# Two of seven key places multiplied on GpSimd a group early, two score chunks on TensorE instead of three, and two reorderings on ScalarE and TensorE

## The chip, the cores and the metric

The kernel runs on one core of a Trainium2 chip. The metric is the device time of one execution in microseconds. Times of the kernel before: 274.39 us median of three runs (274.38 to 275.56).

## The reference, cut to what matters

The input is `x` of shape (16, 512, 128) in float32. With `xn = layernorm(x)` the output is `x + attention(xn) + experts(xn)`.

```python
q, k, v = xn @ w_q + b_q, xn @ w_k + b_k, xn @ w_v + b_v     # 16 heads of 8
idx = arange(512)[:, None] + (arange(7) - 3)[None, :]         # a window of 7 neighbours
scores = einsum('bhsd,bhskd->bhsk', q, k[:, :, idx]) / sqrt(8) # -inf outside of the sequence
out = einsum('bhsk,bhskd->bhsd', softmax(scores), v[:, :, idx])
attention = out @ w_o + b_o

logits = xn @ Wg.T + bg                                       # 8 experts
gates, top = top_k(logits, 2); gates = softmax(gates)
h = gelu(einsum('nd,erd->enr', xn, W1))                       # rank 64, erf form
experts = sum_over_top(gates * 2 * einsum('enr,edr->ned', h, W2))
```

## The kernel before, in words

The 8192 tokens are laid out as 128 partitions with 64 consecutive tokens each. They are worked through in 8 groups (`GROUPS`) of 8 positions, and a group in two halves `h` of 4 positions, so that a half is one tile of 128 partitions by 512 numbers. A token's window reaches over neighbouring positions of the same partition; keys, values and queries of all positions lie in one buffer `KV`, in which later groups reuse the places of earlier ones. The places of the first two groups' queries (the first 16 positions of `KV`) are written once, read into `qbank`, and never used again.

Every engine has an order written out by hand: a prologue, then `body(t)` for t = 1 to 7, and an end. Semaphores join the engines. `body(t)` handles the attention scores of group t, and beside them parts of groups t-1 to t+3:

- VectorE: `products(t, h)` (L857) multiplies the query half by the keys at all 7 places of the window, 128x3584 numbers. The query is read from the PSUM bank `qbank[h]`, the keys from `KV`. Between the two halves `low_part` (L805) makes the low part of the normalised, transposed input of group t+2. `scores(t)` (L864) sums half 1's products over the 8 numbers of a head: 3584 numbers give 448 scores. Half 0's scores are summed by TensorE, in three chunks of 128 scores (`TURNED`), and by VectorE for what is left over, `scores_left` (L871): 64 scores out of 512 numbers. Then come the softmax of both halves (with one row statistic of a later group between its steps up to t = 3), `weighted(t, 0)` (L915), `choose(t + 2)` (top two experts), and `weighted(t, 1)`.
- TensorE: `attention_out(t-1, 1)` (L1174) sums the weighted values of the half over the window, `project_out` (L1194) applies w_o, `scores_T(t)` (L1114) turns and sums three chunks of half 0's products, 8 transposes each, `scores(t)` (L1122) turns them back after ScalarE has copied them, `gates_T(t+1)` (L1170) turns the gates, `project(t+2)` (L1070) makes q, k, v and the logits of group t+2, `experts_out(t, h)` (L1133), `hidden(t+1)` (L1157) in 8 chunks with `attention_out(t, 0)` ahead of the last two, and `transposes(t+3)` (L1055).
- ScalarE: copies out of PSUM, the exponentials, the normalisation of group t+3 (L517) and the Gelu of the hidden chunks (L578). TensorE's fourth hidden chunk (`hidden`, i = 3) reuses the bank of the first and so waits for the first Gelu. Exponential and Gelu need different function tables, so that each body has two table loads.
- GpSimd: `gated(t, 0)` (L459, 4 multiplies of 128x512), `weigh(t+1)` (the gates), `gated(t, 1)`, `result(t-1, h)` (L424, the addition to `X`), and for t up to 3 `scale_group(t+4)` (L377). It reads the gates spread over the partitions.
- SyncE: `store(n-2)` waits for `result(n-2, 1)`; behind it in the same queue `spread_out(n)` writes the turned gates to DRAM and reads them back spread over the partitions. `gated(n, 0)` waits for these reads, and at the top of GpSimd's body for the choice of the group t+1.

Dependences that matter here: `products(t, 1)` waits for the end of `attention_out(t-1, 1)`, which reads the same buffer; `attention_out(t, h)` waits for `weighted(t, h)`; `low_part(t+2)` waits for ScalarE's copy of the high part (`transposed_in`, L534), which follows the exponential of the gates (`gate_exp`, L613).

Of the kernel before, what the change touches and what calls it, by code (L numbers as in the profile page):

```python
# [36 lines left out]
TURNED = 3  # L37
TAIL = HALF * WH - TURNED * P
# [20 lines left out]
EARLY = 5  # L59
VAR_STEPS = 5  # L60
# [32 lines left out]
def attention_and_experts(nc, x, w_proj, b_proj, w1, wo, bo, w2, const, out):  # L93
# [6 lines left out]
    with ExitStack() as ctx:  # L100
# [38 lines left out]
        scT = sb("scT", [P, TURNED * P])  # L139
# [19 lines left out]


# [96 lines left out]
        s_qk = sem("s_qk")  # L257
        s_scT = sem("s_scT")
# [27 lines left out]
        def windows(place, first):  # L286

            a = KV[:, bass.ds(first + place, HALF), :]
            return bass.AP(a.tensor, a.offset, [list(a.ap[0]), [DIM, WINDOW], [1, HD]])

# [75 lines left out]
        def _(pool):  # L366
# [94 lines left out]

            def body(t):
                pool.wait_ge(s_top, TOP_STEPS * min(t + 2, GROUPS))
                if t == 1:
                    weigh(t + 1)
                gated(t, 0)
                if t > 1 and active(t + 1):
                    weigh(t + 1)
                gated(t, 1)
                for h in range(2):  # L470
                    result(t - 1, h)
                if active(t + 4):
                    scale_group(t + 4)
# [27 lines left out]
        def _(act):  # L501
# [52 lines left out]
            def group_in(n, positions=range(GROUP)):  # L554

                for j in positions:
                    act.wait_ge(s_qkv, projected(n, j))
                    if j == 0 and past(n, 3):
                        act.wait_ge(s_pv, 2 * n - 4)
                        act.wait_ge(s_qk, 2 * n - 4)  # L560
                    v = KV[:, bass.ds(n * GROUP + (V0 + REACH + j), 1), :]
# [53 lines left out]
            def scores_in(t):  # L615
                act.wait_ge(s_scT, t + 1)
                act.activation(scT[:], chain[0][:, 0:TURNED * P], ACT.Copy).then_inc(s_scT_sb, 1)

# [11 lines left out]
            def body(t, odd):  # L630
                if active(t + 1):
                    gate_exp(t + 1)
                if active(t + 2):
                    transposed_in(t + 2, odd)
# [4 lines left out]
                if active(t + 1):  # L639
                    gates_in(t + 1)  # L640
                if active(t + 2):
                    group_in(t + 2, range(0, 5))
                elif t + 2 == GROUPS:
                    halo_end_in()
                exponentials(t, 0)
# [65 lines left out]
        def _(dve):  # L711
# [128 lines left out]
            def products(t, h):  # L840
# [12 lines left out]
                if past(t, 1):  # L853
                    dve.wait_ge(s_oT, 2 * t + h - 1)
                slot = t * GROUP + h * HALF
                dve.wait_ge(s_q, 2 * t + h + 1)
                nc.vector.tensor_tensor(  # L857
                    prod[h][:], spread(qbank[h][:, 0:1], [0, WINDOW], [1, HD]), windows(K0, slot),
                    ALU.mult).then_inc(s_qk, 1)

            def scores(t):

                dve.wait_ge(s_qk, 2 * t + 2)
                nc.vector.tensor_reduce(qbank[1][:, 0:HALF * WH],  # L864
                                        spread(prod[1][:, 0, 0:1], [HEAD_DIM, HALF * WH], [1, HEAD_DIM]),
                                        AX, ALU.add).then_inc(s_score[1], 1)

            def scores_left(t):

                dve.wait_ge(s_score[0], t + 1)  # L870
                nc.vector.tensor_reduce(qbank[0][:, TURNED * P:HALF * WH],  # L871
                                        spread(prod[0][:, TURNED * P * HEAD_DIM // HD, TURNED * P * HEAD_DIM % HD:],
                                               [HEAD_DIM, TAIL], [1, HEAD_DIM]),
                                        AX, ALU.add).then_inc(s_score_left, 1)
# [165 lines left out]
        def _(pe):  # L1040
# [61 lines left out]
            def scores_T(t):  # L1102


                pe.wait_ge(s_qk, 2 * t + 1)
# [4 lines left out]
                for c in range(TURNED):  # L1110
                    for d in range(HEAD_DIM):
                        p = bass.AP(prod[0][:].tensor, c * P * HEAD_DIM + d,
                                    [list(prod[0][:].ap[0]), [HEAD_DIM, P]])
                        last = nc.tensor.matmul(chain[0][:, c * P:(c + 1) * P], p, ident,  # L1114
                                                is_transpose=True, start=d == 0, stop=d == HEAD_DIM - 1)
                last.then_inc(s_scT, 1)

            def scores(t):

                pe.wait_ge(s_scT_sb, t + 1)  # L1120
                for c in range(TURNED):
# [77 lines left out]
            def body(t, odd):  # L1199
# [139 lines left out]
```

## Time and profile before

| | |
|---|---|
| median of the runs | 274.39 us |
| profiled execution | 276.83 us |
| its span | 273.8 us |
| granted TensorE clock | 0.998 |
| busy: TensorE / VectorE / ScalarE / GpSimd | 255.9 / 257.4 / 167.7 / 144.7 us |

The span is what the trace covers; the profiled execution's own time is 3.0 us longer. The busy times are sums over the whole span. Several engines near full use do not by themselves say which of them sets the end; that is read from the chain of waits, which goes back from the last instruction to what released each one.

### The profile page before, as it was taken

The page shows a single profiled execution, that of the slowest core. Times are in us where ns is not written, and L with a number is a line of the kernel's source. Part 1 is how long each engine was busy: PE and PEld are TensorE (multiplying, and loading weights), DVE is VectorE, ACT ScalarE, POOL GpSimd, SP SyncE. Part 2 cuts the span into 40 slices and gives each one's busy share as a digit, 9 for nine tenths or more (in the row PEclk, how much of TensorE's full clock was granted, in tenths as well). Part 3 has the DMA queues.
Part 4 walks back from the last instruction along what each step waited for, and adds up shares of the span by engine and source line. Part 5 has one row for each costly group of instructions (what it writes and reads, how often), then busy time and mean ns, then how long its engine had stood idle before and what let it go on. Part 6 is the DMA issues. An engine that isn't in the chain of part 4 may idle for free.

```text
span 273.8 us, 5169 instructions
## 1 busy us (share of the span) xinstructions
PE 255.9 (93%) x1856; PEld 235.7 (86%) x1856; DVE 257.4 (94%) x510; ACT 167.7 (61%) x444; POOL 144.7 (53%) x174
## 2 busy tenths in 40 slices
PE   2989887898999999999999999999999999799985
PEld 2577776787999889988999899988998999699975
DVE  4969999999999999999999999998999999999993
ACT  1299987685469676768469656957563743544111
POOL 2633309902797379557954868036921695079100
PEclk9999999999999999999999999999999999999999
DMA  7755393001912670287026700491039302670102
GB/s 220 210 154 154 118 210 63 2 0 62 221 33 84 159 150 0 83 166 142 0 85 155 153 0 19 128 226 20 1 111 204 76 4 81 155 155 2 77 0 77
DMA packets 13399, 27.12 MB, mean 99 GB/s; under 512 B 1079, under 2 KB 2750, under 8 KB 13374
## 3 DMA queue, kind: packets, MB, share of 16 engines
q1 hardware_dynamic: 12940, 26.15, 38.0%
q10 hardware_dynamic: 434, 0.65, 0.7%
q8 instruction: 14, 0.23, 0.4%
q14 instruction: 11, 0.09, 0.1%
HBM read 22.34 MB, written 4.46 MB: 98 GB/s over the span
## 4 chain that ended last, share of the span: by engine, by line
PE 70%; DVE 17%; ACT 9%; DMA 1%; issue 1%; ACTq 0%; DVEq 0%
PE chain L1174 17%; PE ybank L1133 14%; PE front L1157 9%; PE front L1070 7%; PE chain L1114 5%; DVE qbank L864 4%; PE ybank L1194 3%; PE chain L1157 3%; DVE prod L857 3%; DVE prod L915 3%; PE chain L1070 3%; PE front L1055 2%; ACT hid L578 2%; DMA const_sb<-in_const_dram 1%; DVE qbank L900 1%; DVE smax L894 1%
## 5 line engine op out<-in xcount | busy, mean ns | idle before, releaser
L459 POOL TENSOR_TENSOR hid<-hid,spread_gates 128x512 f32<-128x512 f32 x64 | 80.1, 1285 | 46.4 <-DMA spread_gates<-gates_dram 35.0
L857 DVE TENSOR_TENSOR prod<-qbank,KV 128x3584 f32<-128x3584 f32 x16 | 62.2, 3886 | 1.0 <-PE chain L1174 0.9
L915 DVE TENSOR_TENSOR prod<-qbank,KV 128x3584 f32<-128x3584 f32 (+2 forms) x19 | 62.1, 3292 | 0.0
L1133 PEld LDWEIGHTS ybank<-w_sb,hid 128*128 128x128 f32 x512 | 59.7, 192 | 0.7
L1133 PE MATMUL ybank<-w_sb,hid 128*128 128x128 f32 x512 | 59.7, 275 | 0.0
L1174 PE MATMUL chain<-const_sb,prod 128*128 128x128 f32 x413 | 47.8, 273 | 2.3 <-DVE prod L915 1.6
L1174 PEld LDWEIGHTS chain<-const_sb,prod 128*128 128x128 f32 x413 | 45.7, 141 | 4.3 <-issue 1.8
L578 ACT ACTIVATE hid<-front 128x512 f32<-128x512 f32 x48 | 27.3, 593 | 7.6 <-PE front L1157 5.4
L864 DVE TENSOR_REDUCE qbank<-prod 128x448 f32<-128x3584 f32 x8 | 31.1, 3894 | 0.2
L1114 PE MATMUL chain<-const_sb,prod 128*128 128x128 f32 x192 | 22.8, 275 | 0.0
L601 ACT ACTIVATE qbank<-qbank 128x448 f32<-128x448 f32 x16 | 8.4, 528 | 23.0 <-DVE qbank L900 22.6
L414 POOL TENSOR_TENSOR group_rstd<-group_rstd,const_sb 128x8 f32<-128x8 f32 (+1 forms) x6 | 8.6, 1432 | 26.0 <-DVE group_rstd L745 26.0
L1114 PEld LDWEIGHTS chain<-const_sb,prod 128*128 128x128 f32 x192 | 22.2, 193 | 0.1
L1157 PE MATMUL front<-x_hi,w_lo 128*128 128x512 f32 x48 | 20.7, 432 | 1.6 <-ACT logit L568 1.0
L1070 PE MATMUL front<-wp_lo,x_hi 128*128 128x392 f32 x48 | 17.1, 357 | 2.6 <-DVE x_lo L805 1.7
L562 ACT ACTIVATE KV<-front 128x256 f32<-128x256 f32 x48 | 18.7, 390 | 1.4 <-PE front L1070 1.4
L517 ACT ACTIVATE xn<-X,group_shift,group_rstd 128x127 f32<-128x127 f32 x48 | 19.1, 513 | 0.0
L1157 PE MATMUL front<-x_lo,w_hi 128*128 128x512 f32 x48 | 19.0, 395 | 0.0
L1157 PE MATMUL front<-x_hi,w_hi 128*128 128x512 f32 x48 | 18.9, 394 | 0.0
L607 ACT ACTIVATE oT_sb<-chain 128x512 f32<-128x512 f32 x14 | 8.4, 598 | 15.7 <-PE chain L1174 15.7
L424 POOL TENSOR_TENSOR X<-X,oT_sb 128x512 f32<-128x512 f32 x14 | 17.7, 1286 | 0.0
L1070 PE MATMUL front<-wp_hi,x_lo 128*128 128x392 f32 x48 | 16.4, 342 | 0.0
(154 smaller groups left out, 505.6 us busy)
## 6 DMA issues: line engine op xcount, KB each, us to landing
spread_gates<-gates_dram SPq DMA_DIRECT2D x32, 512.0 KB, 8.8
X<-in_x_dram SPq DMA_DIRECT2D x7, 512.0 KB, 3.6
out_dram<-X SPq DMA_DIRECT2D x7, 512.0 KB, 2.8
X<-in_x_dram SPq DMA_DIRECT2D x2, 256.0 KB, 4.4
out_dram<-X SPq DMA_DIRECT2D x2, 256.0 KB, 2.0
prod<-in_x_dram SPq DMA_DIRECT2D x2, 168.0 KB, 4.9
prod<-in_w_dram ACTq DMA_DIRECT2D x1, 256.0 KB, 5.7
w_sb<-in_w_dram SPq DMA_DIRECT2D x1, 256.0 KB, 3.8
```

Of the source, the lines that this page charges most:

```text
L459: nc.gpsimd.tensor_tensor(hid[:, i, :], hid[:, i, :], spread_gates[:, m, h * HD:(h + 1) * HD], ALU.mult).then_inc(s_hidg, 1)
L517: last = act.activation(xn[:, j, 0:FREE], X[:, bass.ds(n * GROUP + j, 1), 0:FREE], ACT.Identity, bias=shift[:, j:j + 1], scale=rstd[:, j:j ...
L562: act.activation(spread(v, [(K0 - V0) * DIM, 2], [1, DIM]), rounds[j % 3][:, 0:2 * DIM].rearrange("p (c n) -> p c n", c=2), ACT.Copy)
L578: act.activation(hid[:, i, :], rounds[i % 3][:], ACT.Gelu).then_inc(s_hid, 1)
L857: nc.vector.tensor_tensor(prod[h][:], spread(qbank[h][:, 0:1], [0, WINDOW], [1, HD]), windows(K0, slot), ALU.mult).then_inc(s_qk, 1)
L864: nc.vector.tensor_reduce(qbank[1][:, 0:HALF * WH], spread(prod[1][:, 0, 0:1], [HEAD_DIM, HALF * WH], [1, HEAD_DIM]), AX, ALU.add).then_in ...
L915: return nc.vector.tensor_tensor(spread(prod[h][:, 0, first * DIM:first * DIM + 1], [HD, WINDOW], [HEAD_DIM, pairs], [1, HEAD_DIM]), sprea ...
L1070: last = nc.tensor.matmul(bank[:, 0:width], a, b[:, 0:width], start=i == 0, stop=i == 2)
L1114: last = nc.tensor.matmul(chain[0][:, c * P:(c + 1) * P], p, ident, is_transpose=True, start=d == 0, stop=d == HEAD_DIM - 1)
L1133: last = nc.tensor.matmul(ybank[h][:, j * DIM:(j + 1) * DIM], hid[:, h * CHUNKS + m, j * P:(j + 1) * P], w2_sb[:, m, :], start=False, stop ...
L1157: last = nc.tensor.matmul(rounds[i % 3][:], a[:, m * P:(m + 1) * P], c[:, h * HALF:(h + 1) * HALF, :], start=a is w1_lo, stop=a is w1_hi a ...
L1174: last = nc.tensor.matmul(bank[:, j * P:(j + 1) * P], prod[h][:, k, j * DIM:(j + 1) * DIM], ident, is_transpose=True, start=k == 0, stop=k ...
```

## The change

Four edits. For groups 2 to 7, GpSimd forms the products of both halves at the first 2 of the 7 places of the window (`AHEAD = 2`, two multiplies of 128x1024), one body early, behind the results and ahead of `scale_group`, into the 16 dead places of `KV`. VectorE forms the other 5 places (128x2560), and sums half 1 in two instructions, one for each buffer. For these groups TensorE turns two chunks of half 0 in place of three, the first of them from GpSimd's products, and `scores_left` on VectorE grows from 64 scores to 192. On ScalarE `transposed_in(t+2)` stands ahead of `gate_exp(t+1)`, and `gates_in(t+1)` behind the first five positions of `group_in(t+2)`. On TensorE `gates_T(t+1)` stands behind `project(t+2)`.

```diff
-TURNED = 3
+TURNED = (3, 3, 2, 2, 2, 2, 2, 2)
+AHEAD = 2
+AHEAD_FROM = 2
@@ GpSimd
+            def products_ahead(n):
+                pool.wait_ge(s_qkv_sb, projected(n, GROUP - 1))
+                for h in range(2):
+                    if n == AHEAD_FROM:
+                        pool.wait_ge(s_q, 4)
+                    elif h == 0:
+                        pool.wait_ge(s_scT, n)
+                    else:
+                        pool.wait_ge(s_score[1], n)
+                    slot = n * GROUP + h * HALF
+                    nc.gpsimd.tensor_tensor(ahead[h][:], spread(KV[:, slot, 0:1], [0, AHEAD], [1, HD]),
+                                            spread(windows(K0, slot), [DIM, AHEAD], [1, HD]),
+                                            ALU.mult).then_inc(s_ahead, 1)
@@ GpSimd, body(t)
                 for h in range(2):
                     result(t - 1, h)
+                if AHEAD_FROM <= t + 1 < GROUPS:
+                    products_ahead(t + 1)
                 if active(t + 4):
                     scale_group(t + 4)
@@ ScalarE, body(t)
+                if active(t + 2):
+                    transposed_in(t + 2, odd)
                 if active(t + 1):
                     gate_exp(t + 1)
-                if active(t + 2):
-                    transposed_in(t + 2, odd)
...
-                if active(t + 1):
-                    gates_in(t + 1)
                 if active(t + 2):
                     group_in(t + 2, range(0, 5))
                 elif t + 2 == GROUPS:
                     halo_end_in()
+                if active(t + 1):
+                    gates_in(t + 1)
@@ VectorE, products and scores
+                k = by_pool(t)
                 nc.vector.tensor_tensor(
-                    prod[h][:], spread(qbank[h][:, 0:1], [0, WINDOW], [1, HD]), windows(K0, slot),
-                    ALU.mult).then_inc(s_qk, 1)
+                    prod[h][:, k:WINDOW, :], spread(qbank[h][:, 0:1], [0, WINDOW - k], [1, HD]),
+                    spread(windows(K0, slot + k), [DIM, WINDOW - k], [1, HD]), ALU.mult).then_inc(s_qk, 1)
...
+                if n:
+                    dve.wait_ge(s_ahead, aheads(t, 1))
+                    last = nc.vector.tensor_reduce(qbank[1][:, 0:n],
+                                                   spread(ahead[1][:, 0, 0:1], [HEAD_DIM, n], [1, HEAD_DIM]),
+                                                   AX, ALU.add)
@@ TensorE, scores_T and body(t)
+                early = by_pool(t) * HW // P
+                if early:
+                    pe.wait_ge(s_ahead, aheads(t, 0))
+                for c in range(TURNED[t]):
+                    if c == early:
+                        pe.wait_ge(s_qk, 2 * t + 1)
+                    src = ahead[0] if c < early else prod[0]
...
+                if active(v):
+                    project(v, odd)
                 if active(u):
                     gates_T(u)
-                if active(v):
-                    project(v, odd)
```

How TensorE's rows in the body of t = 2 move. Before, from the sum of the attention of group 1 (L1174) over the output projection, the turned score chunks (L1114), and the turned gates (L1170) to the projection of group 4 (L1070):

```order
L1174 MATMUL chain<-const_sb,prod 128x128 x28
L1194 MATMUL ybank<-w_out,oT_sb 128x128 x4
L1114 MATMUL chain<-const_sb,prod 128x128 x24
L1194 MATMUL ybank<-w_out,oT_sb 128x128 x4
L1122 MATMUL qbank<-const_sb,scT 128x128 x3
L1170 MATMUL chain<-const_sb,gates 128x128
L1070 MATMUL front<-wp_lo,x_hi 128x392
```

The same place in the changed kernel, whose line numbers differ (L1222, L1242, L1160, L1170, L1112 are the five functions in the order above, L1218 is the turning of the gates, L1178 the start of the experts' output):

```order
L1222 MATMUL chain<-const_sb,prod 128x128 x28
L1242 MATMUL ybank<-w_out,oT_sb 128x128 x4
L1160 MATMUL chain<-const_sb,KV 128x128 x8
L1160 MATMUL chain<-const_sb,prod 128x128 x8
L1242 MATMUL ybank<-w_out,oT_sb 128x128 x4
L1170 MATMUL qbank<-const_sb,scT 128x128 x2
L1112 MATMUL front<-wp_lo,x_hi 128x392
...
L1112 MATMUL front<-wp_hi,x_hi 128x392
L1218 MATMUL chain<-const_sb,gates 128x128
L1178 MATMUL ybank<-bias_r,ones_r 128x512
```

16 transposes stand where 24 stood, half of them from GpSimd's products, two chunks are turned back in place of three, and the gates stand behind all 24 matrix products of the projection.

VectorE in the body of t = 2, before: the multiplies (L857), the low part (L805), the sums (L864, L871), a row statistic and the first maximum of the softmax:

```order
L857 TENSOR_TENSOR prod<-qbank,KV 128x3584
L805 TENSOR_TENSOR x_lo<-front,x_hi 128x512 x2
L857 TENSOR_TENSOR prod<-qbank,KV 128x3584
L864 TENSOR_REDUCE qbank<-prod 128x448
L871 TENSOR_REDUCE qbank<-prod 128x64
L728 BN_STATS group_st<-X 128x6
L894 TENSOR_REDUCE smax<-qbank 128x64
```

And in the changed kernel, where L891 multiplies, L899 and L904 sum half 1, and L913 sums what is left of half 0:

```order
L891 TENSOR_TENSOR prod<-qbank,KV 128x2560
L838 TENSOR_TENSOR x_lo<-front,x_hi 128x512 x2
L891 TENSOR_TENSOR prod<-qbank,KV 128x2560
L899 TENSOR_REDUCE qbank<-prod 128x320
L904 TENSOR_REDUCE qbank<-KV 128x128
L913 TENSOR_REDUCE qbank<-prod 128x192
L761 BN_STATS group_st<-X 128x6
L936 TENSOR_REDUCE smax<-qbank 128x64
```

Both multiplies are shorter by 1024 numbers, the left-over sum is longer by 1024 (a score is the sum of 8), and one instruction is added.

## Rows read from the trace of the kernel before

**Rows 1.** The page: busy time, share of the span and instructions of each engine.
```profile
PE 255.9 (93%) x1856; PEld 235.7 (86%) x1856; DVE 257.4 (94%) x510; ACT 167.7 (61%) x444; POOL 144.7 (53%) x174
```
**Rows 2.** The chain that ended last: start us, us, what; bodies 2 and 3.
```profile
100.79 0.89 PE ybank L1194 x8
...
105.60 0.33 PE chain L1170
...
130.97 0.89 PE ybank L1194 x8
131.87 2.67 PE chain L1114 x24
...
135.43 0.33 PE qbank L1122 x3
...
139.11 1.08 PE front L1070 x6
...
149.90 1.40 PE front L1157 x6
...
160.92 0.89 PE ybank L1194 x8
```
**Rows 3.** The same chain, last two bodies.
```profile
219.48 3.90 DVE prod L857
223.41 3.90 DVE qbank L864
...
237.58 3.25 PE chain L1174 x28
...
245.38 3.90 DVE prod L857
```
**Rows 4.** VectorE in order of time: start us, us, line, operation.
```profile
126.06 3.88 DVE L857 TENSOR_TENSOR prod<-qbank,KV 128x3584 f32<-128x3584 f32 x1
129.86 1.28 DVE L805 TENSOR_TENSOR x_lo<-front,x_hi 128x512 fp32r<-128x512 f32 x2
131.06 3.88 DVE L857 TENSOR_TENSOR prod<-qbank,KV 128x3584 f32<-128x3584 f32 x1
134.98 3.90 DVE L864 TENSOR_REDUCE qbank<-prod 128x448 f32<-128x3584 f32 x1
138.78 0.68 DVE L871 TENSOR_REDUCE qbank<-prod 128x64 f32<-128x512 f32 x1
...
155.88 3.88 DVE L857 TENSOR_TENSOR prod<-qbank,KV 128x3584 f32<-128x3584 f32 x1
...
205.00 3.88 DVE L915 TENSOR_TENSOR prod<-qbank,KV 128x3584 f32<-128x3584 f32 x1
```
**Rows 5.** ScalarE in order of time, body 3; in brackets idle before and its releaser.
```profile
127.66 1.28 ACT L613 ACT_TABLE_LOAD   x1
...
129.07 1.06 ACT L534 ACTIVATE x_hi<-front 128x512 fp32r<-128x512 f32 x2
...
142.40 0.53 ACT L601 ACTIVATE qbank<-qbank 128x448 f32<-128x448 f32 x1 [0.39 <-DVE qbank L900]
...
147.00 1.28 ACT L578 ACT_TABLE_LOAD   x1
148.54 1.30 ACT L578 ACTIVATE hid<-front 128x512 f32<-128x512 f32 x2 [0.25 <-PE front L1157]
```
**Rows 6.** GpSimd in order of time, bodies 3 and 4.
```profile
124.76 5.02 POOL L459 TENSOR_TENSOR hid<-hid,spread_gates 128x512 f32<-128x512 f32 x4 [3.35 <-DMA spread_gates<-gates_dram]
...
137.99 2.56 POOL L424 TENSOR_TENSOR X<-X,oT_sb 128x512 f32<-128x512 f32 x2
147.13 0.21 POOL L377 TENSOR_TENSOR group_mean<-group_st 128x8 f32<-128x8 f32 x1 [6.57 <-ACT xn L517]
...
151.02 0.20 POOL L407 TENSOR_TENSOR group_shift<-group_mean,group_rstd 128x8 f32<-128x8 f32 x1
152.38 5.02 POOL L459 TENSOR_TENSOR hid<-hid,spread_gates 128x512 f32<-128x512 f32 x4 [1.16 <-DMA spread_gates<-gates_dram]
```

More of the change, by code:

```diff
@@ L36 @@
 HW = HALF * HEADS
-TURNED = 3
-TAIL = HALF * WH - TURNED * P
+TURNED = (3, 3, 2, 2, 2, 2, 2, 2)
 CHUNKS = EXPERTS * RANK // P
@@ L138, in attention_and_experts @@
         ssum = [sb(f"ssum{h}", [P, HW]) for h in range(2)]
-        scT = sb("scT", [P, TURNED * P])
+        scT = sb("scT", [P, max(TURNED) * P])
         oT_sb = [sb(f"oT_sb{h}", [P, HD]) for h in range(2)]
@@ L158, in attention_and_experts @@
         gates_dram = nc.dram_tensor("gates_dram", (EXPERTS, GROUP * P), f32, kind="Internal").ap()
+        ahead = [KV[:, AHEAD * HALF * h:AHEAD * HALF * (h + 1), :].rearrange("p (k j) n -> p k (j n)", k=AHEAD)
+                 for h in range(2)]
         early_at = [0, 0]
@@ L257, in attention_and_experts @@
         s_qk = sem("s_qk")
+        s_ahead = sem("s_ahead")
         s_scT = sem("s_scT")
@@ L289, in windows, with by_pool, aheads @@
             return bass.AP(a.tensor, a.offset, [list(a.ap[0]), [DIM, WINDOW], [1, HD]])
+        def by_pool(t):
+            return AHEAD if t >= AHEAD_FROM else 0
+        def aheads(t, h):
+            return 2 * (t - AHEAD_FROM) + h + 1
         def spread(a, *dims):
@@ L560, in group_in @@
                         act.wait_ge(s_qk, 2 * n - 4)
+                        if by_pool(n - 3):
+                            act.wait_ge(s_ahead, aheads(n - 3, 1))
                     v = KV[:, bass.ds(n * GROUP + (V0 + REACH + j), 1), :]
@@ L616, in scores_in @@
                 act.wait_ge(s_scT, t + 1)
-                act.activation(scT[:], chain[0][:, 0:TURNED * P], ACT.Copy).then_inc(s_scT_sb, 1)
+                n = TURNED[t] * P
+                act.activation(scT[:, 0:n], chain[0][:, 0:n], ACT.Copy).then_inc(s_scT_sb, 1)
             def halo_end_in():
@@ L1102, in scores_T @@
             def scores_T(t):
-                pe.wait_ge(s_qk, 2 * t + 1)
                 if past(t, 1):
@@ L1109, in scores_T @@
                     pe.wait_ge(s_gT_sb, 1)
-                for c in range(TURNED):
+                early = by_pool(t) * HW // P
[5 more added lines that the diff above has]
+                    src = ahead[0] if c < early else prod[0]
+                    first = src[:, c * P // HW:c * P // HW + 1, 0:1]
                     for d in range(HEAD_DIM):
-                        p = bass.AP(prod[0][:].tensor, c * P * HEAD_DIM + d,
-                                    [list(prod[0][:].ap[0]), [HEAD_DIM, P]])
+                        p = bass.AP(first.tensor, first.offset + d, [list(first.ap[0]), [HEAD_DIM, P]])
                         last = nc.tensor.matmul(chain[0][:, c * P:(c + 1) * P], p, ident,
@@ L1120, in scores @@
                 pe.wait_ge(s_scT_sb, t + 1)
-                for c in range(TURNED):
+                if TURNED[t] * P <= by_pool(t) * HW:
+                    pe.wait_ge(s_qk, 2 * t + 1)
+                for c in range(TURNED[t]):
                     last = nc.tensor.transpose(qbank[0][:, c * P:(c + 1) * P], scT[:, c * P:(c + 1) * P], ident)
```

15 lines of the change are left out of this document (9 added, 6 removed).

## The prediction

> **What bounds the kernel now.** I read the page's busy times first, then the chain of waits, then the engines in order of time around one middle body.
>
> The busy times show two engines near full use, TensorE 255.9 us and VectorE 257.4 us of 273.8, and GpSimd with room at 144.7 [rows 1]. That doesn't say which sets the end. The chain does. Until 219 us it runs through TensorE alone, piece behind piece, and there only what TensorE does is worth anything directly. As the mark of a body I take the start of the first output projection, which is the end of `attention_out(t-1, 1)`: 100.79, 130.97 and 160.92 us for t = 2, 3, 4, so body 2 lasts 30.18 us and body 3 29.95; two more bodies repeat the pattern [rows 2]. From 219.48 us the chain is on VectorE: in bodies 6 and 7 it goes from `products(t, 1)` over the sum (223.41) and the softmax to the weighted values, back to TensorE's sum at 237.58, and to the next `products(t, 1)` at 245.38 [rows 3].
>
> VectorE is nearly as long. Its `products(t, 0)` starts at 126.06 and at 155.88, 29.82 us apart [rows 4], against TensorE's 29.95. A change that shortened TensorE alone would gain 0.1 us a body.
>
> **The change, part by part.**
>
> *TensorE, bodies 2 to 7.* 24 transposes take 2.67 us [rows 2], so eight fewer save 0.89. Three chunks turned back take 0.33 (at 135.43) [rows 2], so one fewer saves 0.11. Sum 1.00 us a body, and a middle body would take 28.95. It reads its first chunk from another SBUF buffer, which I cost at nothing; that buffer was filled a body earlier.
>
> *VectorE, bodies 2 to 7.* Start to start, a multiply of 3584 numbers costs 3.80 (126.06 to 129.86), the sum of 3584 also 3.80 (134.98 to 138.78), and two multiplies of 512 numbers cost 1.20 together (129.86 to 131.06), so one costs 0.60 [rows 4]. The line through 512 and 3584 is (3.80 - 0.60) / 3072 = 1.042 ns a number, or 1.07 us for 1024. A multiply of 2560 then costs 2.73; bounds are 2.71 (in proportion to 3.80) and 3.80 (nothing saved). The two multiplies save 2.14. Half 1's sum is 2.73 for 2560 numbers plus 1.13 for 1024, 3.86 in place of 3.80: 0.06 lost. The left-over sum grows by 1.07. The net saving is 1.01 us, and 29.82 becomes 28.81. Both engines fall by the same amount, which is why this can pay at all.
>
> Where VectorE saves matters. `products(t, 0)` gets 1.07 shorter ahead of TensorE's release of `products(t, 1)`; behind that release, -1.07 + 0.06 + 1.07 leaves 0.06 more. Before, VectorE came to `products(3, 1)` at 131.06, TensorE had released it at 130.97 [rows 2, 4]. Now VectorE is there first and waits some tenths for TensorE, in every body. From that release to the end of the weighting VectorE needs 155.88 - 131.06 = 24.82, now 24.88 [rows 4]; with 3.06 for TensorE's sum this round trip is about 28.0 and leaves TensorE's 28.95 in charge.
>
> *ScalarE's round trip.* A second one is tighter. From `products(3, 1)` at 131.06 to the second exponential at 142.40 are 11.34 us; from there to the end of the table load for Gelu (147.00 + 1.28) 5.88; the first Gelu takes 0.65 (half of 1.30) [rows 4, 5]. That is 17.87, plus 0.06 now, and TensorE's fourth hidden chunk waits for it. In the chain that chunk starts at 149.90 and the body ends at 160.92, 11.02 later [rows 2]. With about 0.1 of semaphores the round trip is 29.05, against TensorE's 28.95: a stall of 0.1 us in the bodies that normalise a later group (2, 3 and 4). Before, 0.9 us of slack lay there (148.98 against 149.90).
>
> *Gates behind the projection.* In body 2 the turning of the gates stands in the chain with 0.33 us [rows 2], waiting for GpSimd; body 2 was 0.23 longer than body 3. Behind the projection the gates are long ready, so 0.23 comes back once. In the other bodies it overlaps its neighbour and gains nothing. The turned gates reach ScalarE some 3.5 us later, but SyncE can't send them sooner: it first stores the results of the group before, which end at 137.99 + 2.56 = 140.55 [rows 6]. TensorE's projection of body 3 ends at 139.11 + 1.08 = 140.19 [rows 2], less 1.0 of saving at 139.2, and with 0.3 each for turning and copying the gates are there by 139.9; so this wait is hidden by 0.7 us. The copy also stands ahead of the first exponential, which VectorE releases near 140.8: hidden.
>
> *High parts ahead of the exponential.* They move up by 1.41 us (129.07 - 127.66) [rows 5], in time for a VectorE that reaches `low_part` 1.07 sooner, at 128.8. Left where they were (done at 130.13) they would have cost VectorE 0.7 us of its new slack, no more. The exponential is 1.06 us later. In body 3 the first gated multiplies end at 129.78 [rows 6], so the gates start about 0.5 later there. From body 4 on the gates are later by the full 1.06, on an engine with room.
>
> *GpSimd.* It gets two multiplies of 128x1024 behind the results. One of 512 takes 5.02 / 4 = 1.25 us [rows 6]. Bounds for 1024: 1.25 (free) and 2.51 (in proportion); I take 2.5, as an instruction's fixed part can't be large in a row of four like ones. They run from 140.55 to 145.6. The next work, `scale_group`, waited for ScalarE until 147.13 (6.57 us idle) and ends at 151.22, 4.1 later; the next gated multiplies waited for their DMA until 152.38 [rows 6]. So all 5.0 us are hidden by that idle time; without cover they would cost up to 5.0 a body. The load of a body is 20.0 + 5.0 = 25 us. The loop over GpSimd and DMA (15.8 us from 124.76 to 140.55, then 11.8 to 152.38) is 27.6, also under 28.95. Neither TensorE nor VectorE waits for `s_ahead`: it is set some 15 us early.
>
> *One rule against it.* VectorE's 3584-number multiply takes 3.88 us at 126.06, while GpSimd multiplies (124.76 to 129.78), and 3.88 at 205.00; the two engines show no contention for this operand form (query from PSUM, keys from SBUF) [rows 4, 6]. The Trainium skill, Perfetto Trace Analysis ("Optimizing Scalar/DVE Operations"), warns that GpSimd and VectorE share an SBUF read port, so offloading between the two "might not help"; its page SBUF — State Buffer ("Who interferes with whom") narrows this to VectorE instructions with two SBUF inputs or in a 2-port mode. By the first reading each of the added multiplies would block VectorE; by the second none does, and the trace agrees with the second.
>
> **The sum.** Body 2: 30.18 - 1.00 - 0.23 + 0.1 = 29.05, saves 1.1. Bodies 3 and 4: save 0.9 each. Body 5 normalises nothing, so it saves 1.0. Together 3.9 to 4.0 by the end of `attention_out(5, 1)`. Bodies 6 and 7 gain nothing: the chain lies on VectorE behind the release [rows 3], where the change adds 0.06 each, and in between on a TensorE sum that waits for the weighted values. What VectorE and TensorE save outside that path becomes waiting. Bodies 0 and 1 are as before. Total 4.0 - 0.1 = 3.9 us. The profiled execution would go from 276.83 (span 273.8 and 3.0 around it) to 272.9; on the median of 274.39, which lies 2.4 below it, the same 3.9 gives 270.5 us.
>
> **The rivals.**
>
> 1. *VectorE takes the lead.* If a narrower multiply doesn't shrink by the line (say 3.0 in place of 2.73) or a sum of 1024 costs 1.4, VectorE's body is 29.3 and not 28.8, and ScalarE's round trip grows by 0.3 too. For: the margin between 28.81 and 28.95 is small, and the shapes aren't in the trace. Against: two points of different operations lie on one plausible line. Or ScalarE's stall is 0.4 and not 0.1. Either way 4 x 0.4 less: saves 2.2, giving 272.2.
> 2. *All six groups gain the full 1.0.* This holds if in bodies 6 and 7 `products(t, 1)` had waited for VectorE and not for TensorE: 6.0 + 0.2, giving 268.2. Against: the chain enters both from TensorE [rows 3].
> 3. *Nothing is gained*, since another wait fills the gap: the gated multiplies, later by 1.06 us, make the experts' output wait, or the copy of the gates delays the exponentials. A stall of 1.0 in each of four bodies gives 274.4. Against: the margins above, at least 0.5 us each.
> 4. *Slower: GpSimd becomes the bound.* Its place is bodies 1 to 3, where `scale_group` (4.1 us) follows. With P for one added multiply the body lasts 15.8 + 4.1 + 2P; this passes 28.95 at P = 4.5 and the old 29.95 at P = 5.0. At P = 6, through the repeated query operand or four access steps, it is 31.9, so +2 in three bodies, and bodies 4 and 5 save 1 each: 274.4 + 6 - 2 = 278.4. For: no row shows this form. Against: 1.25 us for 512 numbers with two SBUF inputs.
> 5. *Slower: the port is shared after all.* VectorE stands still for up to 5.0 us in each of six bodies, so a body takes up to 28.81 + 5.0 = 33.8, 3.9 more than before: up to 23 us, 297. This is where the first rule of the skill above would lead. Against: the equal 3.88.
>
> **How the numbers follow.** Forecast 0.62, rival 1 0.14, rival 2 0.06, rival 3 0.10, rival 4 0.06, rival 5 0.02. A measurement tells 0.5% (1.4 us) from no change, so faster means below 273.0: the forecast, rivals 1 and 2, with a little of rival 3: 0.83. Same: 0.09; slower: 0.08. The range: the upper end takes in rival 1 and part of the way to rival 3, 273.2. The lower end takes the forecast with no stall on ScalarE (0.3), 0.2 more from body 2 and half of rival 2, 269.0. Outside are 0.2.
>
> **What would show it.** In the new trace: the added GpSimd multiplies at 2.5 us, `scale_group` behind them without delay for the gated ones; VectorE's narrow multiply near 2.8 busy and a wait of some tenths for TensorE ahead of every `products(t, 1)`; marks 29.0 to 29.1 us apart in bodies 2 to 4 and about 1.0 shorter than before in body 5; a small TensorE gap at the fourth hidden chunk; and the last two bodies as long as before, with more idle time on TensorE. Wrong would be: bodies 6 and 7 shorter too, a GpSimd wait ahead of the experts' output, or VectorE rows that are longer whenever GpSimd multiplies.

## The result and the profile after

The changed kernel takes 272.89 us in the median (271.08 to 273.27, four runs) against 274.98 for the kernel before in the same comparison. The ratio is 0.9899, 95% interval 0.9858 to 0.9939: 2.8 us faster, with 1.7 to 3.9 in the interval. The ratio isn't taken from the medians alone, which lie 2.1 us apart. In the ratios here and below, executions more than 1.5% above the fastest of their kernel are left out. The prediction was 270.5 us, 3.9 less than before, in a range of 269.0 to 273.2. The direction holds and the time is inside the range, 0.3 us from its upper end. The gain is 1.1 us short in the middle of its interval, and the forecast's 3.9 lies at the interval's edge. The trace shows where the rest is.

The page of the changed kernel, its busy times and the row of granted clocks in 40 slices of the span:

```profile
span 271.5 us, 5088 instructions
PE 251.9 (93%) x1802; PEld 231.0 (85%) x1802; DVE 251.3 (93%) x516; ACT 167.2 (62%) x444; POOL 172.6 (64%) x186
PEclk9999999999999999999999999999999999999979
L486 POOL TENSOR_TENSOR KV<-KV 128x1024 f32<-128x1024 f32 x12 | 28.3, 2382 | 0.0
```

Against [rows 1] TensorE does 4.0 us less, VectorE 6.1 less, and GpSimd 27.9 more, nearly all of it in twelve multiplies of 2.38 us. One slice near the end has a lower clock, which the profile before did not have.

The chain that ended last, of the changed kernel (start us, us, what). Its line 1242 is the first output projection, 891 `products`, 1222 the attention sums, 1205 the hidden chunks, 547 the normalisation, 610 table load and Gelu, 957 the weighting:

```profile
97.59 3.07 PE chain L1222 x28
100.69 2.83 DVE prod L891
...
129.96 2.84 DVE prod L891
...
142.94 3.02 ACT xn L547 x8
145.98 1.28 ACT L610
147.27 0.61 ACT hid L610
147.92 1.67 PE front L1205 x6
...
159.20 0.89 PE ybank L1242 x8
...
188.15 0.89 PE ybank L1242 x8
...
215.74 2.83 DVE prod L891
...
229.97 3.80 DVE prod L957
233.90 3.25 PE chain L1222 x28
...
241.71 2.84 DVE prod L891
...
256.55 1.93 DVE prod L957
258.53 2.67 PE front L1222 x14
261.20 2.28 PE chain L1222 x14
```

The marks of the prediction (end of `attention_out(t-1, 1)`) are now at 100.66 (97.59 + 3.07), 129.94, 159.20, 188.15 and 215.72, against 100.79, 130.97, 160.92, 190.88 and 219.45 before [rows 2, 3]. The last two come from these pieces of the chain before (216.38 + 3.07 = 219.45); the third is its last weighting:

```profile
190.88 0.89 PE ybank L1194 x8
...
216.38 3.07 PE chain L1174 x28
...
260.16 3.87 DVE prod L915 x2
```

For bodies 6 and 7 the table takes the starts of `products(t, 1)` as marks, which lie 0.03 us or less behind. Body by body, in us:

| stretch | before | after | saved | predicted |
|---|---|---|---|---|
| body 2 | 30.18 | 29.28 | 0.90 | 1.13 |
| body 3 | 29.95 | 29.26 | 0.69 | 0.9 |
| body 4 | 29.96 | 28.95 | 1.01 | 0.9 |
| body 5 | 28.57 | 27.57 | 1.00 | 1.0 |
| body 6 | 25.90 | 25.97 | -0.07 | -0.06 |
| body 7 and the end | 28.4 | 29.8 | -1.4 | -0.06 |

The span's 2.3 us are 3.60 won in bodies 2 to 5, 1.4 lost in the last two bodies and the end, and 0.1 won at the start. The chain also says what makes bodies 2 and 3 longer than 28.95: it leaves TensorE at `products(t, 1)`, and runs through VectorE's softmax to ScalarE's normalisation, table load and first Gelu (147.27) to TensorE's fourth hidden chunk (147.92). That is the round trip of the prediction.

The loss at the end comes from the clock. From the last weighting (256.55) to the end of the span the changed kernel takes 14.95 us; before it took 13.64 (260.16 to 273.8). Two sums of 14 transposes take 2.67 and 2.28 us there. TensorE in order of time, first the kernel before, then the changed kernel:

```profile
262.14 1.75 PE L1174 MATMUL front<-const_sb,prod 128*128 128x128 f32 x14 [1.16 <-DVE prod L915]
```

```profile
252.84 3.44 PE L1336 MATMUL front<-const_sb 128*128 128x128 f32 x30
258.53 2.67 PE L1222 MATMUL front<-const_sb,prod 128*128 128x128 f32 x14 [2.25 <-DVE prod L957]
```

and the changed kernel's busy times in stretches of 1 us (us, length, busy us and instructions of PE, PEld, DVE, ACT, POOL; then the granted clock, DMA share, GB/s):

```profile
258.00:259.00 1.00, 0.47 (x4) 0.47 (x5) 1.00 (x2) 0.00 (x0) 0.00 (x0) 1.00 0.00 0
259.00:260.00 1.00, 1.00 (x8) 1.00 (x7) 1.00 (x1) 0.00 (x0) 0.00 (x0) 0.59 0.00 0
260.00:261.00 1.00, 1.00 (x7) 1.00 (x6) 1.00 (x2) 0.00 (x0) 0.00 (x0) 0.50 0.00 0
261.00:262.00 1.00, 1.00 (x6) 1.00 (x6) 1.00 (x1) 0.38 (x1) 0.00 (x0) 0.50 0.00 0
262.00:263.00 1.00, 1.00 (x9) 1.00 (x8) 1.00 (x2) 0.00 (x0) 0.00 (x0) 0.70 0.00 0
```

TensorE was idle for 2.25 us, because its own part of body 7 is 1.0 us shorter while VectorE's isn't. The granted clock then fell to 1.2 GHz (0.50) for some 3.5 us and came back to 2.4. Before, the idle time was 1.16 us and the clock stayed up: the first sum of 14 took 1.75 us.

That it is the clock, and not the idle time or the order of the work, is shown by three kernels of the experiments below that have the same last body with the same idle time, but kept the clock there. In the kernel with the split normalisation, in the one with `gate_exp` back in its old place, and in the one with `gates_T` back in its old place, TensorE was idle for 2.25 us as well, the first sum took 1.75 us, and the end took 13.69, 13.64 and 13.67 us. So the low clock costs 1.3 us there. The first sum in the kernel with the split normalisation:

```profile
256.68 1.75 PE L1225 MATMUL front<-const_sb,prod 128*128 128x128 f32 x14 [2.25 <-DVE prod L960]
```

### The profile page after: what moved, and what is told of

The parts are those of the page before. It is cut to its first block, busy times and chain, and to the rows that moved or that the text cites. A ratio compares the mean times of both kernels' runs of the same rounds, so it can differ in the third digit from the quotient of the medians.

```text
span 271.5 us, 5088 instructions
## 1 busy us (share of the span) xinstructions
PE 251.9 (93%) x1802; PEld 231.0 (85%) x1802; DVE 251.3 (93%) x516; ACT 167.2 (62%) x444; POOL 172.6 (64%) x186
## 4 chain that ended last, share of the span: by engine, by line
PE 58%; DVE 23%; ACT 13%; issue 3%; DMA 1%; ACTq 0%; DVEq 0%
PE chain L1222 17%; PE ybank L1181 9%; PE front L1205 9%; PE front L1112 4%; DVE qbank L899 4%; DVE prod L891 4%; ACT xn L547 3%; DVE qbank L913 3%; PE chain L1205 3%; PE chain L1160 2%; DVE qbank L942 2%; DVE prod L957 2%; DVE smax L936 2%; PE front L1097 2%; ACT hid L610 2%
## 5 line engine op out<-in xcount | busy, mean ns | idle before, releaser
L891 DVE TENSOR_TENSOR prod<-qbank,KV 128x2560 f32<-128x2560 f32 (+1 forms) x16 | 49.4, 3086 | 4.3 <-PE chain L1222 4.3
L1222 PE MATMUL chain<-const_sb,prod 128*128 128x128 f32 x413 | 48.6, 275 | 2.7 <-DVE prod L957 1.9
L1222 PEld LDWEIGHTS chain<-const_sb,prod 128*128 128x128 f32 x413 | 46.5, 142 | 4.5 <-issue 2.6
L486 POOL TENSOR_TENSOR KV<-KV 128x1024 f32<-128x1024 f32 x12 | 28.3, 2382 | 0.0
L899 DVE TENSOR_REDUCE qbank<-prod 128x320 f32<-128x2560 f32 (+1 forms) x8 | 24.7, 3093 | 0.2
L1112 PE MATMUL front<-wp_lo,x_hi 128*128 128x392 f32 x48 | 17.1, 357 | 2.6 <-DVE x_lo L838 1.7
L627 ACT ACTIVATE qbank<-KV 128x512 f32<-128x512 f32 x16 | 9.5, 598 | 14.2 <-DVE g_sel L869 10.9
L1112 PE MATMUL front<-wp_hi,x_hi 128*128 128x392 f32 x48 | 16.4, 342 | 0.0
L1112 PE MATMUL front<-wp_hi,x_lo 128*128 128x392 f32 x48 | 16.4, 342 | 0.0
```

Of the source, the lines that this page charges most:

```text
L486: nc.gpsimd.tensor_tensor(ahead[h][:], spread(KV[:, slot, 0:1], [0, AHEAD], [1, HD]), spread(windows(K0, slot), [DIM, AHEAD], [1, HD]), AL ...
L891: nc.vector.tensor_tensor(prod[h][:, k:WINDOW, :], spread(qbank[h][:, 0:1], [0, WINDOW - k], [1, HD]), spread(windows(K0, slot + k), [DIM, ...
L899: last = nc.vector.tensor_reduce(qbank[1][:, n:HALF * WH], spread(prod[1][:, by_pool(t), 0:1], [HEAD_DIM, HALF * WH - n], [1, HEAD_DIM]), ...
L1112: last = nc.tensor.matmul(bank[:, 0:width], a, b[:, 0:width], start=i == 0, stop=i == 2)
L1222: last = nc.tensor.matmul(bank[:, j * P:(j + 1) * P], prod[h][:, k, j * DIM:(j + 1) * DIM], ident, is_transpose=True, start=k == 0, stop=k ...
```

## The experiments

All ratios are to the kernel before, run beside them.

**Does the clock explain the end?** More and fewer idle transposes ahead of the end:

```diff
-TAIL_WARM = 30
+TAIL_WARM = 45    # in the changed kernel (first run); 20 in the kernel before (second run)
```

> The changed kernel with 45 instead of 30 idle transposes ahead of the end (TAIL_WARM). Theory A (the clock): in the changed kernel TensorE idles 2.25 us ahead of the last sums and the granted clock falls to 1.2 GHz from 258.6 to 262.4 us, so that the end from VectorE's last weighting (256.55) to 271.5 takes 14.95 us against 13.64 before (260.16 to 273.8). 15 more transposes at 0.115 us fill 1.7 us of the idle time; the clock stays at 2.4 GHz, the end takes 13.6 to 13.8 us, and the kernel gets 1.3 us faster than the changed one (some 4 us faster than before). Rival B (the end is longer for another reason, DMA or the order of VectorE's parts): no change within 0.3 us.

Measured: ratio 0.9892 (0.9872 to 0.9912), not the gain that was expected. The profile splits the answer. At the end the theory holds: the idle time is 0.62 us, the sums take 1.75 us again, and from the last weighting to the end are 13.7 us. But in this execution the clock fell in body 6 instead, in the other place where TensorE waits for VectorE's weighted values:

```profile
232.89 4.91 PE L1222 MATMUL chain<-const_sb,prod 128*128 128x128 f32 x28 [1.93 <-DVE prod L957]
...
259.18 1.75 PE L1222 MATMUL front<-const_sb,prod 128*128 128x128 f32 x14 [0.62 <-DVE prod L957]
```

28 transposes took 4.91 us there instead of 3.25 in the changed kernel, and body 6 lasted 27.64 us (214.72 to 242.36) instead of 25.97. So the change lengthens two holes in TensorE's work to about 2 us, from 1.41 to 1.93 in body 6 and from 1.16 to 2.25 at the end, and mending one leaves the other.

> The kernel before with 20 instead of 30 idle transposes ahead of the end. Theory A: the idle time ahead of the last sums grows from 1.16 to some 2.3 us, as in the changed kernel, the granted clock falls in the last sums, and the kernel gets 1.2 to 1.4 us slower. Rival B: the same time as before within 0.3 us.

Measured: ratio 1.0011 (0.999 to 1.0031), so the time moved by 0.3 us where 1.2 to 1.4 were expected, and the interval ends at 0.9: that much was a miss. The profile has the mechanism (2.26 us idle, then 2.58 and 2.57 us for the two sums, and 14.89 us from the last weighting to the end instead of 13.64), but not every execution does: of the twelve, nine show a mean clock of 0.994 with a mean span of 273.6 us, three a clock of 1.00 with 272.4. The difference of 1.2 us within this kernel is the size looked for; but executions of the kernel before spread over 271.9 to 275.0 with a mean clock of 1.00, so the comparison cannot confirm it.

**Are the last two bodies worth the work?**

```diff
-TURNED = (3, 3, 2, 2, 2, 2, 2, 2)
+TURNED = (3, 3, 2, 2, 2, 2, 3, 3)
...
+AHEAD_TO = 6
...
-            return AHEAD if t >= AHEAD_FROM else 0
+            return AHEAD if AHEAD_FROM <= t < AHEAD_TO else 0
...
-                if AHEAD_FROM <= t + 1 < GROUPS:
+                if AHEAD_FROM <= t + 1 < AHEAD_TO:
```

> The changed kernel with GpSimd's early products and two turned chunks for groups 2 to 5 alone; groups 6 and 7 are done as before. Theory (the last two bodies gain nothing, since their path lies on VectorE behind TensorE's release): nothing of the gain by body 5 (3.7 us) is lost, 0.12 us more are won in bodies 6 and 7, and TensorE's idle time ahead of the end is again 1.2 us, so that the clock stays up and the end takes 13.6 us: about 1.4 us faster than the changed kernel. Rival (the early products help in bodies 6 and 7 as well): 1 to 2 us slower than the changed kernel, apart from the clock.

Measured: 0.9869 (0.9848 to 0.989), 3.6 us faster than before; the changed kernel has 0.9899 and, in a second comparison, 0.9917. Leaving the edit out of groups 6 and 7 wins 0.8 to 1.3 us by those centres, though the intervals overlap. In the profile body 6 lasts 25.90 and body 7 with the end 28.46, both as before, and the rival falls. With the holes as short as before (1.47 and 1.16 us) all six executions have a mean clock of 0.998 or more.

**Which wait makes bodies 2 and 3 long?** The normalisation in two halves (`normalise` takes the positions as an argument for it):

```diff
                 if active(t + 3):
-                    normalise(t + 3)
+                    normalise(t + 3, range(0, HALF))
                 if active(t + 1):
                     hidden(t + 1, range(0, 3))
+                    if active(t + 3):
+                        normalise(t + 3, range(HALF, GROUP))
                     q_in(t + 1, 0)
```

> The changed kernel with ScalarE's normalisation of group t+3 in two halves of 4 positions, the second behind the first three Gelus (where ScalarE idles 2.4 us) instead of ahead of them. Theory C (ScalarE's round trip makes bodies 2 and 3 last 29.28 instead of 28.95): the first Gelu is ready 1.6 us sooner, TensorE's fourth hidden chunk does not wait, bodies 2 and 3 last 28.95, and the kernel gets 0.7 us faster than the changed one. Rival D (the 0.33 us come from another wait, as of VectorE): bodies 2 and 3 stay at 29.3. Risk: scale_group on GpSimd waits for the end of the normalisation and starts 4 us later, which pushes the gated multiplies by some 2 us into 4 us of slack.

Measured: 0.9892 (0.986 to 0.9924), 0.2 to 0.7 us faster than the changed kernel by the centres, within the noise. The bodies answer more sharply than the ratio. In its chain (1245 is the first output projection):

```profile
99.47 0.89 PE ybank L1245 x8
...
128.42 0.89 PE ybank L1245 x8
...
157.37 0.89 PE ybank L1245 x8
...
186.31 0.89 PE ybank L1245 x8
```

28.95, 28.95 and 28.94 us: the stall is gone, theory C holds, and in these bodies the chain runs through TensorE alone again. In this execution the clock also stayed at 1.00, though TensorE had the same 2.25 us of idle time ahead of the end, and the span was 268.4 us. The six executions spread from 268.4 to 271.5 with mean clocks of 1.00 to 0.987. An idle time of that length does not always bring the clock down.

**The two lessons together.** The split as above, and three chunks again for groups 6 and 7, where TensorE has time and VectorE has not:

```diff
-TURNED = (3, 3, 2, 2, 2, 2, 2, 2)
+TURNED = (3, 3, 2, 2, 2, 2, 3, 3)
```

> Two edits to the changed kernel: the normalisation split as in e4_norm_split, and three turned chunks again for groups 6 and 7 alone (TURNED = (3, 3, 2, 2, 2, 2, 3, 3)), while GpSimd's early products stay for all groups. Theory: in bodies 6 and 7 the path lies on VectorE behind TensorE's release, and TensorE has idle time there; with the third chunk back on TensorE, VectorE's left-over sum is 0.60 instead of 1.67 us, so each of the two bodies gets 1.0 us shorter than before (25.91 becomes 24.9), and TensorE's idle times shrink from some 2.3 to 0.4 us in body 6 and at the end, so that the granted clock stays up. With bodies 2 to 5 at 28.95, 28.95, 28.95 and 27.55 the sum is 1.2 + 1.0 + 1.0 + 1.0 + 1.0 + 1.0 = 6.2 us less than before (ratio 0.977). Rival (TensorE's sums become the bound in bodies 6 and 7, or the end is set otherwise): 4.2 us or less.

Measured: 268.81 us in the median, ratio 0.9779 (0.9754 to 0.9805), 6.1 us faster than before. Its chain (894 is `products`, 902, 907 and 916 the sums, 960 the weighting):

```profile
100.99 0.89 PE ybank L1245 x8
...
129.95 0.89 PE ybank L1245 x8
...
215.44 2.84 DVE prod L894
218.30 2.83 DVE qbank L902
221.13 1.13 DVE qbank L907
222.25 0.60 DVE qbank L916
...
240.35 2.83 DVE prod L894
```

Body 2 lasts 28.96 and body 6 24.91, 1.0 less than before; from 240.35 to the end of its span at 267.8 are 27.45 us, also 1.0 less. TensorE waits 0.36 us in body 6 and 0.18 us ahead of the end. Its interval lies below that of the changed kernel. The clock did not stay up in all of them: two of the six executions have a mean of 0.994, with no profile to say where it fell.

**The changed kernel again.**

> The changed kernel once more, as the reference for the runs beside it. Expected: ratio 0.987 to 0.990; of the executions, most with a mean granted clock of 0.994 (one stretch at 1.2 GHz) and the shorter ones with a clock of 1.0.

Measured: 0.9917 (0.9887 to 0.9946), the centre just outside what was expected. In the profile bodies 2 to 6 agree with the first profile of this kernel within 0.02 us, and the end takes 14.9 us at the low clock again. All ten executions of the changed kernel in the two comparisons have a mean clock of 0.994, those with the shorter spans (269.3) too, against what was expected; of 59 executions of the kernel before, eight have. So a drop comes with this kernel. The mean doesn't say where it lies: the two profiles have it at the end, but a kernel with the same holes has it in body 6 (see the reorderings below), and in three other profiles it fell at 42 us, behind a hole of 1.7 us that all these kernels have. The spread of 2 us is from elsewhere: in the profiles of these kernels, which differ little in their first 95 us, the mark of body 2 lies anywhere from 99.5 to 101.0 us.

**One engine relieved without the other.**

```diff
-TURNED = (3, 3, 2, 2, 2, 2, 2, 2)
+TURNED = (3,) * 8        # first run
-AHEAD_FROM = 2
+AHEAD_FROM = 8           # second run
```

> The changed kernel with three turned chunks for all groups (TensorE not relieved; VectorE relieved by 2.0 us a body). Theory (TensorE sets bodies 2 to 5, VectorE sets 6 and 7): bodies 3 to 5 stay at 29.95 (28.56 for body 5), body 2 loses its 0.23 us of waiting for the gates, bodies 6 and 7 get 1.0 us shorter each: 2.2 us less than before (ratio 0.992). Rival (VectorE's work counts in all bodies): 6 us less.

Measured: 0.9933 (0.9908 to 0.9958), 1.8 us. Marks at 99.72, 129.64, 159.59 and 189.54: 29.92, 29.95 and 29.95. Then 28.56, 24.90 (218.12 to 243.02) and 27.5 to the end. It goes as the theory has it, and it gave the idea for the version above: with the third chunk on TensorE the early products are worth 1.0 us each in bodies 6 and 7.

> The changed kernel without GpSimd's early products (AHEAD_FROM = 8): two turned chunks for groups 2 to 7, so TensorE does 1.0 us less a body than before and VectorE 1.07 us more. Theory (both engines have to be relieved together): VectorE's body is 29.8 + 1.07 = 30.9 us and sets bodies 2 to 5, and bodies 6 and 7 get 1.07 longer each: some 5 us slower than before (ratio 1.019). Rival (TensorE alone counts until body 5): 2 us faster than before.

Measured: 1.0274 (1.025 to 1.0298), 7.5 us slower where 5 were expected. Bodies 2 and 3 last 30.87 and 30.88, VectorE's 30.9 as worked out (`products(t, 1)` starts at 100.97, 131.84, 162.72). Bodies 4 and 5, in which VectorE makes no row statistics, last 30.03 and 28.75, less than expected. What goes beyond the theory is the clock, behind idle times of 2.28 and 3.23 us: body 6 lasts 28.61 us where 26.97 was due (25.90 + 1.07), and body 7 with the end 30.9 where 29.5 was due. The page's slices:

```profile
PEclk9999999999999999999999999999999999799979
```

**The two reorderings alone.** The kernel before with `transposed_in` ahead of `gate_exp`, and `gates_T` and `gates_in` behind the projection:

> The kernel before with the two reorderings alone (high parts ahead of the exponential of the gates; gates turned behind the projection, and their copy behind the first five positions). Theory: body 2 loses 0.2 us, nothing else changes: 0.2 us less than before, within the noise (ratio 0.999). Rival (the later exponential of the gates makes GpSimd and the experts' output late): 0.5 us or more slower.

Measured: 0.9985 (0.9964 to 1.0006). Body 2 lasts 29.93 (100.98 to 130.91) instead of 30.18, the others are unchanged.

**Each reordering taken back from the changed kernel.**

> The changed kernel with ScalarE's exponential of the gates again ahead of the high parts. Theory: the high parts are done 1.4 us later, at 158.3 instead of 156.9 in body 4, and VectorE's low part ends by 158.9, still ahead of the release of its next multiply at 159.24: no change within 0.3 us of the changed kernel. Rival: VectorE comes late by 0.7 us a body, 2 to 3 us slower.

Measured: 0.9918 (0.9896 to 0.994), the changed kernel's value. Bodies 2 to 5: 29.27, 29.24, 28.95 and 27.6. This reordering brings nothing that can be measured. The clock fell in body 6 this time (27.62 us in place of 25.97) and not at the end, behind the same two holes as in the changed kernel:

```profile
232.86 4.90 PE L1222 MATMUL chain<-const_sb,prod 128*128 128x128 f32 x28 [1.93 <-DVE prod L957]
...
259.13 1.75 PE L1222 MATMUL front<-const_sb,prod 128*128 128x128 f32 x14 [2.25 <-DVE prod L957]
```

> The changed kernel with the gates turned again ahead of the projection, and copied ahead of it. Theory: in body 2 GpSimd has the gates ready at 106.0, while TensorE reaches them at 104.5 now that it has one chunk less: a stall of 1.5 us in body 2 (of which 0.33 replace the stall at the fourth hidden chunk), in the other bodies the gates come 0.4 to 1 us ahead of TensorE: 1.2 us slower than the changed kernel. Rival (the place of the gates makes no difference): the same time within 0.3 us.

Measured: 0.9941 (0.9917 to 0.9964), 0.7 to 1.2 us slower than the changed kernel by the centres, with intervals that overlap. The stall is in the trace of TensorE:

```profile
106.02 0.33 PE L1218 MATMUL chain<-const_sb,gates 128*128 128x128 f32 x1 [1.70 <-POOL gates L461]
```

Body 2 lasts 30.9 us (100.5 to 131.42) instead of 29.28, 1.6 more. Bodies 3 to 6 are equal, and the end is 1.3 us shorter, since the clock stayed up in this execution. So the gates behind the projection are worth little alone and 1.6 us here, because TensorE reaches the place sooner.

**Is GpSimd's work hidden?** Each early multiply done twice:

```diff
+                    nc.gpsimd.tensor_tensor(ahead[h][:], ..., ALU.mult).then_inc(s_again, 1)
+                    pool.wait_ge(s_again, aheads(n, h))
                     nc.gpsimd.tensor_tensor(ahead[h][:], ..., ALU.mult).then_inc(s_ahead, 1)
```

> The changed kernel with each of GpSimd's twelve early multiplies done twice in a row (9.5 us a body in place of 4.7, 28 us in all). Theory (GpSimd's idle time hides them): GpSimd's round of bodies 1 to 3 becomes 15.8 + 9.5 + 4.1 = 29.4 us, just above the 29.28 of the changed kernel, and the 1.8 us by which the gated multiplies come later fit into their slack of 4.6 us ahead of the experts' output: no change within 0.5 us of the changed kernel. Rival (the added multiplies cost VectorE time through the shared port, or GpSimd is on the path): 3 to 28 us slower.

Measured: 0.9974 (0.9941 to 1.0007), 1.6 to 2.1 us slower than the changed kernel by the centres: neither what was expected nor the rival's 3 to 28. No work of GpSimd's stands in its chain. What got slower is one small instruction of VectorE. VectorE in order of time, body 5 of this kernel (869 is `g_dif`, the difference of the two best logits, both inputs in SBUF; 962 the weighting):

```profile
208.04 2.24 DVE L869 TENSOR_TENSOR g_dif<-g_sorted 128x8 f32<-128x8 f32 x1
210.21 0.34 DVE L874 TENSOR_TENSOR g_sel<-const_sb,qbank 128x64 f32<-128x64 f32 x2
210.47 3.88 DVE L962 TENSOR_TENSOR prod<-qbank,KV 128x3584 f32<-128x3584 f32 x1
```

and GpSimd at the same time:

```profile
207.89 2.36 POOL L491 TENSOR_TENSOR KV<-KV 128x1024 f32<-128x1024 f32 x1
212.21 5.00 POOL L473 TENSOR_TENSOR hid<-hid,spread_gates 128x512 f32<-128x512 f32 x4 [1.96 <-DMA spread_gates<-gates_dram]
```

In the changed kernel the same instruction takes 0.15 us (at 179.04). Here GpSimd is still multiplying when VectorE reaches it, and it lasts 0.82 to 2.24 us in five bodies, until the GpSimd instruction is over (207.89 + 2.36 = 210.25). Body 5 becomes 29.42 us (188.36 to 217.78) instead of 27.57. From the start of `products(2, 1)` to that of `products(6, 1)` (100.27 to 217.78) it is 2.5 us more than in the changed kernel. Bodies 2 and 3 last 29.34 us each (100.27, 129.61, 158.95), in step with a GpSimd that has no pause left (the first multiply of each round starts at 114.45, 143.79 and 173.14). The large multiply at 210.47, with its one input from SBUF, takes 3.88 as always. The Trainium skill's page SBUF — State Buffer ("Who interferes with whom") states that a VectorE instruction with two SBUF inputs contends with a GpSimd instruction that reads SBUF, and that one with at most one SBUF input, outside the 2-port modes, doesn't. The trace agrees with both halves. So rival 5 of the prediction has a true core that the changed kernel avoids by where it places the multiplies: they take 4.7 us a body and end 1.3 to 5.1 us ahead of this instruction in all five bodies (in body 4 at 173.95 against 179.04). Doubled they reach it.

## Why the prediction was right or wrong

*TensorE's saving of 1.00 us a body:* right. Bodies 4 and 5 saved 1.01 and 1.00, and 28.95 was met to the digit.

*VectorE's durations:* right. The multiply of 2560 numbers takes 2.81 busy, and start to start 2.74 (154.85 to 157.59 by the low part behind it), where the line gave 2.73; the two sums of half 1 take 2.73 and 1.13, the left-over sum 1.67. VectorE waits for TensorE ahead of `products(t, 1)` by 0.37 us in body 4, as foretold. So the first half of rival 1, VectorE in the lead, falls. Its second half, a stall of 0.4 us on ScalarE's round trip, came true in part.

*The stall on ScalarE's round trip:* the place and mechanism were right, the size was off. I had 0.1 us in bodies 2, 3 and 4; it was 0.33 and 0.31 in bodies 2 and 3, near rival 1's 0.4. The round trip up to the fourth chunk was met (129.96 + 17.96 = 147.92, worked out as 17.93). The rest of the body was taken as 11.02 and took 11.28: I measured it from a piece of the chain that starts 0.16 us behind its instruction (149.74 in TensorE's order of time), and TensorE restarts 0.10 late after a wait (0.34 to the second instruction of the chunk instead of 0.24). Body 4, which has no row statistics on VectorE, had no stall at all; the sum counted it as one of three. Cost: 0.23 + 0.21 - 0.11 = 0.3 us.

*Gates behind the projection:* the saving in body 2 was right (0.25 alone). That it guards against 1.6 us in this kernel was not seen.

*High parts ahead of the exponential:* right to cost it at nothing.

*GpSimd's multiplies:* 2.38 us against 2.5, and hidden: behind them GpSimd still waits 2.5 to 8.6 us for its DMA ahead of the next gated multiplies. Rival 4 falls, and rival 3 too, as bodies 4 and 5 gain the full 1.0. Rival 5, the port, was rejected on the right rows for VectorE's large multiplies; its small instruction with two inputs from SBUF was not looked at, and was safe by its distance in time alone, which is luck.

*Bodies 6 and 7 gain nothing:* the step that failed. They gained nothing indeed, so rival 2 falls, but the last one lost 1.4 us. "What VectorE and TensorE save outside that path becomes waiting" was true, and the waiting was costed at nothing. TensorE's idle time ahead of the last sums went from 1.16 to 2.25 us, its clock fell to 1.2 GHz, and the end took 1.3 us more. With the 0.3 of the stall that is the 1.6 us by which the profile's gain of 2.3 falls short of 3.9; by the ratio it is short by 1.1. The range held because its upper end, 273.2, made room for rival 1 and a part of rival 3, not for this: 272.89 lies nearer to rival 1's 272.2 than to the forecast, and mostly for a reason that none of the rivals names. I had looked at the granted clock as one number (0.998), and not asked what the new holes in TensorE's work would do to it.

*One edit for all groups:* it should not have been made alike everywhere. Where VectorE sets the pace, the third chunk belongs on TensorE; 2.0 us lay there.

*Small slips in the sums:* rival 1's 4 x 0.4 less leaves 2.3 us saved and not 2.2, and rival 3 comes to 274.5 and not 274.4. VectorE's 29.82 us a body was read in body 3, where it makes row statistics; in body 4 it is 29.18 (155.88 to 185.06), so that the margin against TensorE was small in bodies 2 and 3 alone.

## What to carry to other kernels

When two engines are balanced in the middle of a program, ask at each end of it which of them sets the pace, and move work for that stretch alone. Ask of every saving off the path what the idle time does to the clock of TensorE. And to judge 1 us here, compare the distances between marks in the chain, not spans: in the two profiles of the changed kernel `products(2, 1)` started at 100.69 and at 99.51 us.

## What the runs showed of the hardware

After a hole in its work TensorE's granted clock fell to 0.50 in several profiles, for about 3.5 us. Behind 1.9 to 2.3 us in body 6 it fell in four (28 transposes in 4.9 instead of 3.25 us, body 6 longer by 1.6 to 1.7 us). Behind 2.25 us at the end it fell in both profiles of the changed kernel (the first 14 transposes in 2.67 instead of 1.75 us in one of them, the end longer by 1.3 us). Behind 1.7 us, at 42 us from the start, it fell in three. It need not: behind the same 2.25 us it stayed up in four profiles, those with the split normalisation, with each reordering taken back, and with the doubled multiplies. Behind the shorter holes of the kernel before, 1.4 us in body 6 and 1.2 at the end, it stayed up in every profile that has them. What decides between the cases is open.

A VectorE instruction of 128x8 numbers with two inputs in SBUF took 0.15 us, and 0.82 to 2.24 us beside a GpSimd multiply of 128x1024, with whose end it ended.

The table load of ScalarE took 1.28 us, and the first Gelu started right behind it (145.98 and 147.27). The Trainium skill, ScalarE: Activation LUTs ("What ACT_TABLE_LOAD costs"), gives about 1.28 us for the load and a further 1.38 us of drain, 2.66 together. An estimate with the page's drain puts the start of the fourth hidden chunk at 149.3 and not at 147.92. The load's length agrees with the trace, the drain doesn't show in it, and the measurement decides.
